# Rotating the keys of a cross-attention kernel: the exchanged rows added by accumulating transfers of GpSimd's queue, and the key operations in a new order

**Trace summary.** The page is one execution under the profiler, slowest core; times in us unless marked ns, Lnnn a source line. Parts: engine busy times, 40 slices in busy tenths (PEclk is TensorE's granted clock), DMA queues, the critical chain, the costliest instruction groups (busy, mean ns, idle before and its releaser), DMA issues.

```text
span 532.3 us, 7171 instructions
## 1 busy us (share of the span) xinstructions
PE 467.5 (88%) x2540; PEld 289.0 (54%) x2540; DVE 426.1 (80%) x710; ACT 230.3 (43%) x320; POOL 35.7 (7%) x46
## 2 busy tenths in 40 slices
PE   0567789898989989898989899898989779999997
PEld 0556455454554545554545545455545356788875
DVE  5967988797988888887979888888879744768876
ACT  1457526446364545464463645454644421443000
POOL 4744600000000000000000000000000000000000
PEclk9769899999999999999999999999999799999999
DMA  8801021111211210131112112101101260000011
GB/s 188 240 18 41 1 64 55 23 40 39 83 39 42 79 41 25 36 95 27 41 38 83 39 42 80 41 25 36 40 22 41 55 223 17 25 0 2 1 39 40
DMA packets 36274, 28.00 MB, mean 53 GB/s; under 512 B 16744, under 2 KB 30064, under 8 KB 36240
## 3 DMA queue, kind: packets, MB, share of 16 engines
q1 hardware_dynamic: 36064, 27.43, 18.7%
q0 software_dynamic: 176, 0.14, 0.2%
HBM read 17.98 MB, written 1.11 MB: 36 GB/s over the span
## 4 chain that ended last, share of the span: by engine, by line
PE 55%; DVE 24%; ACT 6%; issue 6%; SPq 3%; POOL 3%; DMA 3%; ACTq 0%; DVEq 0%
PE psum L983 12%; PE psum L996 11%; PE psum L1123 8%; DVE psum_acc L700 8%; DVE probs L692 7%; ACT probs L470 6%; PE psum L944 5%; PE psum L967 4%; PE psum L927 4%; PE psum L1032 3%; PE psum L1005 3%; PE psum L1039 2%; DVE k_sin L655 2%; DVE k_rot L661 2%; DVE k_rot L656 2%
## 5 line engine op out<-in xcount | busy, mean ns | idle before, releaser
L470 ACT ACTIVATE probs<-psum 128x1024 f32<-128x1024 f32 x128 | 127.8, 1029 | 61.2 <-PE psum L983 61.2
L692 DVE TENSOR_SCALAR probs<-probs 128x1024 f32<-128x1024 f32 x128 | 89.6, 701 | 64.2 <-ACT probs L470 64.1
L996 PE MATMUL psum<-probs,v_sb 128*64 128x512 f32 x512 | 125.4, 611 | 0.0
L700 DVE TENSOR_TENSOR psum_acc<-psum_acc,probs 128x1024 f32<-128x1024 f32 x96 | 118.0, 1230 | 3.3
L983 PE MATMUL psum<-q_hi,k_hi 64*128 64x512 f32 x256 | 59.2, 458 | 31.2 <-DVE k_lo L665 27.1
L451 ACT CAST k_hi<-k_rot 128x512 fp32r<-128x512 f32 x32 | 19.8, 619 | 125.9 <-DVE k_rot L661 125.8
L983 PEld LDWEIGHTS psum<-q_hi,k_hi 64*128 64x128 f32 x256 | 24.5, 187 | 89.5 <-DVE k_lo L665 40.3
L996 PEld LDWEIGHTS psum<-probs,v_sb 128*64 128x64 f32 x512 | 31.3, 137 | 53.9 <-issue 45.2
L983 PE MATMUL psum<-q_hi,k_lo 64*128 64x512 f32 x256 | 51.6, 398 | 0.0
L983 PE MATMUL psum<-q_lo,k_hi 64*128 64x512 f32 x256 | 51.5, 398 | 0.0
L967 PE MATMUL psum<-wv_h,ctxT_h 128*128 128x256 f32 x128 | 39.4, 307 | 0.0
(11 more groups left out here) (139 smaller groups left out, 689.3 us busy)
## 6 DMA issues: line engine op xcount, KB each, us to landing
k_swap<-k_sin SPq DMA_DIRECT2D x128, 64.0 KB, 2.0
rden_b<-rden_scratch SPq DMA_DIRECT2D x32, 128.0 KB, 2.8
attn_T<-in_ctx_dram SPq DMA_DIRECT2D x4, 512.0 KB, 6.9
wqk_raw<-in_L_xattn_Wq_dram SPq DMA_DIRECT2D x8, 256.0 KB, 3.3
wqk_raw<-in_L_xattn_Wkv_dram SPq DMA_DIRECT2D x8, 256.0 KB, 3.5
wv_raw<-in_L_xattn_Wkv_dram SPq DMA_DIRECT2D x8, 256.0 KB, 3.7
W_nat<-in_L_ffn_W_dram SPq DMA_DIRECT2D x1, 2048.0 KB, 11.0
x_sb<-in_x_dram SPq DMA_DIRECT2D x2, 512.0 KB, 4.7
```

The lines of the kernel that those rows point to most:

```text
L470: nc.scalar.activation(probs[:, c % P_SLOTS, :, :], scores[c % 2], ACT.Exp, scale=SCALE).then_inc(exp_done, 1)
L692: nc.vector.tensor_scalar(chunk(c), chunk(c), E_MIN, E_MAX, ALU.max, ALU.min).then_inc(clipped, 1)
L700: nc.vector.tensor_tensor(psum_acc[:, u % 2, :], prev, chunk(c), ALU.add).then_inc(summed, 1)
L996: last = nc.tensor.matmul(o_ps[head_rows(h), :], v_sb[:, u // 2 % 2, j, at + h * DHEAD:at + (h + 1) * DHEAD], probs[:, c % P_SLOTS, h, :], ...
```

**Timings so far.**

- median of 3 runs: 534.53 us (534.49 to 534.69)
- profiled execution: 534.38 us
- its span, first to last instruction: 532.3 us
- TensorE's mean granted clock: 0.978
- busy share TensorE, VectorE, ScalarE, GpSimd: 88%, 80%, 43%, 7%

**Reference program.**

```
x: (2, 512, 256)   context: (2, 1024, 256)   16 heads of 64
lat = layer_norm(layernorm(x));  ctx = layer_norm(context)
q = lat @ Wq;  k, v = split(ctx @ Wkv)
x1, x2 = k[..., :32], k[..., 32:]
k = concat([x1 * cos - x2 * sin, x2 * cos + x1 * sin])
attn = softmax(clip(q @ k^T / 8, -11, 11))
x = x + (attn @ v) @ Wo + bo
x = x + moe(layernorm(x), wg, W, b)        # top-1 routing, capacity 128
```

**Patch.** The transfers L268 leave SyncE's queue, and `k_swap` goes. GpSimd issues them instead, and they add their rows to `k_rot` in place (`accum_op=ALU.add`). VectorE's `rope_sum` goes. `high_k` waits for the transfers themselves. On GpSimd the transfers of unit 0 stand between the `low_turned` of the first batch and those of the second, all others behind the bias sums. On ScalarE and VectorE the casts and subtractions of the keys stand in other places.

```diff
@@ gpsimd
+            def add_swapped(w, half):
+
+                pool.wait_ge(k_terms, 2 * (HALVES * w + half + 1))
+                for r in range(4):
+                    to, of = slice(32 * r, 32 * r + 32), slice(32 * (r ^ 1), 32 * (r ^ 1) + 32)
+                    pool.dma_start(k_rot[to, half, :], k_sin[of, half, :], accum_op=ALU.add).then_inc(k_swapped[half], 16)
...
             for g in range(TURNS):
                 low_turned(0, g)
+            for half in range(HALVES):
+                add_swapped(0, half)
             for g in range(CTX_TURNS):
                 low_turned(1, g)
...
+            for w in range(1, UNITS):
+                for half in range(HALVES):
+                    add_swapped(w, half)
@@ scalar
             def high_k(w, half):
-                act.wait_ge(k_summed, HALVES * w + half + 1)
+                act.wait_ge(k_swapped[half], 64 * (w + 1))
...
-                    if jj == 2 and w < UNITS:
-                        high_k(w, 0)
-                    if jj == 3 and w < UNITS:
-                        high_k(w, 1)
                     if c < ST * UNITS:
                         exp_scores(c)
...
                     if jj == 0 and w < UNITS:
                         high_q(w)
+                    if jj == 1 and w < UNITS:
+                        high_k(w, 0)
+                    if jj == 3 and w < UNITS:
+                        high_k(w, 1)
@@ vector
-            def rope_sum(w, half):
-                dve.wait_ge(k_swapped[half], 64 * (w + 1))
-                dve.wait_ge(k_terms, 2 * (HALVES * w + half + 1))
-                nc.vector.tensor_tensor(k_rot[:, half, :], k_rot[:, half, :], k_swap[:, half, :], ALU.add).then_inc(k_summed, 1)
...
+                    if jj == 2 and w < UNITS:
+                        low_k(w, 0)
                     if c < ST * UNITS:
                         clip_and_sum(c)
-                    if jj == 2 and w < UNITS:
-                        low_k(w, 0)
-                    if jj == 3 and w < UNITS:
-                        low_k(w, 1)
...
                         if jj == 1:
                             rope_terms(w, 1)
-                            rope_sum(w, 0)
-                        if jj == 2:
-                            rope_sum(w, 1)
+                        if jj == 3:
+                            low_k(w, 1)
```

More of the change, by code:

```diff
@@ L96, in xattn_moe_kernel @@
         k_sin = sb("k_sin", [PART, HALVES, BANK])
-        k_swap = sb("k_swap", [PART, HALVES, BANK])
         o_raw = sb("o_raw", [PART, 2, N])
@@ L179, in xattn_moe_kernel @@
         q_done, q_high, q_split = sem("q_done"), sem("q_high"), sem("q_split")
-        k_done, k_terms, k_summed = sem("k_done"), sem("k_terms"), sem("k_summed")
+        k_done, k_terms = sem("k_done"), sem("k_terms")
         k_swapped = [sem(f"k_swapped_{half}") for half in range(HALVES)]
@@ L259, in load_v @@
                 sp.dma_start(wv_raw[:, :, :], Wkv_v[:, :, 1, cols]).then_inc(wv_loaded, 16)
[L261 to L268, removed]
             def turn_sums(u):
@@ L299, in _ @@
             load_v(1)
-            for half in range(HALVES):
-                swap_keys(0, half)
             for u in range(UNITS):
@@ L307, in _ @@
                     load_v((u + 3) // 2)
-                if w < UNITS:
-                    swap_keys(w, 0)
-                else:
+                if w == UNITS:
                     sp.wait_ge(q_done, UNITS)
@@ L316, in _ @@
                     turn_sums(u - 1)
-                if w < UNITS:
-                    swap_keys(w, 1)
                 if u > 0:
@@ L714, in _ @@
             stats_again(1)
-            rope_sum(0, 0)
             normalise_x_again(1)
-            rope_sum(0, 1)
             low_k(0, 0)
```

**Predicted.** TensorE was taken as the bound, apart from its wait for `low_k`. Terms -1.1 - 1.6 - 24.5 - 0.5 = -27.7 us took the profiled 534.38 to 506.7, the median to 506.8 us; 8 in 10 range 502 to 521.

**Outcome.** The kernel now needs 4.6% less time.

The changed kernel takes **510.05 us** (median of four runs, 507.07 to 513.27) against 534.61 (534.49 to 535.31) for the kernel before beside it: ratio 0.954, 95% interval 0.948 to 0.960. The prediction was 506.8 us with a range of 502 to 521. The profiled execution took 510.5 us, its span is 508.5 against 532.3: 23.8 us less, where the sum forecast 27.7.

The account below looks back on a forecast made before the run.

Parts of the forecast that it names:

- (a): Prologue: cast of half 1 of the keys comes 1.1 us earlier; four GpSimd subtractions queued behind the issues stay hidden.
- (b): First unit: its wait of 1.61 us goes, -1.6 us.
- (c): Attention loop: 13 units shrink from 24.41 to 22.53 us without the wait, -24.5 us.
- (d): Last unit with keys and end: `wo_sb` load 2.8 us earlier, TensorE's wait 6.5, lower clock costing 2.3; together -0.5 us.
- What bounds the kernel: Attention loop: away from the one wait for `low_k`, a unit is bound by TensorE, 22.53 us.
- The cause of the wait: Attention loop: `low_k` stands behind an exponential, its clip and running sum; that exponential waits behind a cast for VectorE's late sum.
- L: Time from end of the key products to landing of the fourth accumulating transfer: 5.4 us, nothing lost up to 6.9.
- issues above 1 us: Profile after, GpSimd's queue: transfer issues this long would show the prediction wrong; 0.73 us per issue was assumed.
- Partial gain: Attention loop: transfers land between 6.9 and 9.3 us after the products, about 519 us; chance 0.16.
- the slower rival: GpSimd cannot issue while VectorE works, transfers land 10.3 us after the products, about 557 us; chance 0.12.
- the new bound: Attention loop: GpSimd's issues hold VectorE up to 23.4 us per unit, gain per unit halves, about 518 us; chance 0.08.
- The rule: GpSimd's transfer issues are blocked while VectorE takes both port pairs; two clips among four issues would make landing 6.8 us.

Follow-up runs that it names:

- repeat: The changed kernel run again without any edit, to see where its runs differ: 509.44 us.
- experiments 1 and 2: Against the kernel before: first, the new order alone, copies on SyncE and sums on VectorE, 512.05 us; second, accumulating transfers alone in the old order, 513.62 us.
- experiment 3: Changed kernel with each accumulating transfer split into two of half the columns: 541.75 us, ratio 1.011 to the kernel before.
- experiment 7: Changed kernel with GpSimd's four subtractions behind the first unit's issues moved to VectorE, behind the first unit's `low_k`: 506.23 us.
- experiment 5: Loads of `wo_sb` and the gate's weights issued one unit earlier on SyncE: 501.97 us in the changed kernel, 501.00 in the kernel with the order alone.

**Why the prediction came near, and where it missed.**

The terms of the sum against two profiles of the changed kernel:

| term | forecast | first profile | repeat |
|---|---|---|---|
| (a) and (b), up to the second unit | -2.7 | -0.2 | +1.2 |
| (c), 13 units | -24.5 | -25.3 | -25.3 |
| (d), last unit and end | -0.5 | +1.7 | -0.2 |
| span | -27.7 | -23.8 | -24.4 |

- **What bounds the kernel** held: without the wait a unit is as long as TensorE's work, 22.47 us (forecast 22.53).
- **The cause of the wait** was half told. The prediction followed the chain through the late exponential, but it priced both edits as one; experiments 1 and 2 show two delays in series, either of which may go. Nothing in the sum depended on it, but whoever wanted only one of the edits would have been misled: the loop owes the transfers 0.19 us per unit, 2.5 us in all (22.66 against 22.47).
- **L** was 5.4 in the forecast and 5.3 to 6.0 in the loop. The landing was taken as 3.2 and is 3.1; the issues were taken as 0.73 and run at 0.8 to 1.0 (four in 3.14 to 4.04 us). The single records of the issues are longer, 1.36 in the median, and issues above 1 us were a sign named for being wrong; but the records overlap, and L counts the group. Partial gain and the slower rival needed L above 6.9, which a unit reached only with eight issues (experiment 3); the new bound did not come either, VectorE's 19.1 to 19.6 us being near the forecast's 19.2.
- **The rule** of the Trainium skill, "SBUF — State Buffer", section "Who interferes with whom", on issues blocked by VectorE put L at an estimated 6.8, 1.4 us up for two clips. The trace bears out a smaller part: the group of issues with two clips beside it took 4.04 us, the shortest group 3.14 (beside one clip), so 0.9 at most.
- **(a) is the step that failed.** It said that the cast of half 1 comes 1.1 us earlier and that four subtractions behind the issues are hidden. The first is nearly so: the cast is at 48.52 in the first profile and at 48.29 in the repeat, where the earlier trace rows has 49.06. The second is wrong. In the kernel before the subtractions lay apart, between other work (the earlier trace rows shows the last); behind the issues they run one after the other, beside VectorE's small operations on the statistics of the second half, which wait for them. The normalising ends at 52.46 instead of 48.43, TensorE's transposes wait for it, and the first score starts at 54.26 (52.00 in the repeat) instead of 50.41. That is 5 us later than (a) had it, and by luck only half of it reaches the second unit: before, TensorE then waited 3.15 us for the exponential of the first chunk, and in the first profile 0.76. With the subtractions elsewhere it starts at 49.30 (experiment 7), the second unit at 73.76, 2.8 us earlier than before: the -2.7 that (a) and (b) had forecast. The same section of the Trainium skill's "SBUF — State Buffer", "Who interferes with whom", which the prediction read for the issues alone, also says that a VectorE instruction with two operands in SBUF contends with a GpSimd instruction that reads SBUF, and that such contention is an exclusive lock. The rows agree that VectorE waits: 0.16 became 2.44 and ended with the subtraction. An operation with one operand in SBUF (L584, 1.88 us) was held up as well. VectorE before, and TensorE's transposes in the changed kernel:

```profile
45.48 0.16 DVE L574 TENSOR_TENSOR rs_b<-rs_b,var 128x4 f32<-128x4 f32 x1
...
46.08 2.35 DVE L591 TENSOR_SCALAR probs<-probs,mv,rstd 128x256 f32<-128x256 f32 x4
```

```profile
52.51 1.82 PE L888 MATMUL psum<-ident,probs 128*128 128x128 f32 x8 [3.78 <-DVE probs L587]
```

- **(d)** was right in its parts, with a wide scatter. The load was issued 2.9 us earlier in its unit (forecast 2.8), the wait was 8.3 and 6.6 (6.5), the lower clock followed and cost 2.5 us (2.3: 16 products in 6.2 instead of 3.7 us). In the first profile the load took 7.7 us to its first use, in the repeat 6.0 and before 5.7; that is 1.7 of the 1.9 us between the two columns. What I had not asked is why the load stands where it does; experiment 5 shows that the transfer had no need to wait for the spreading, and that its place costs 8 us in the faster kernel.

**What to carry to other kernels.**

When a product waits for a chain of several late steps, compare the overrun with the delay of each step before rebuilding all of them: here either of two edits took out nearly all of it, and the second paid 0.2 us per unit. Work that is pushed back on an engine's queue is hidden only if nothing on another engine shares with it what it meets there; list what lies beside it at its new time, small operations too. And after a loop has been shortened, look at the loads that were just in time for the old one: the one here cost 8 us, a third of what the change gained, and went with a change of place in a queue.

**What was not expected of the hardware.**

- A VectorE operation on 128x4 values, 0.16 to 0.23 us by itself, took up to 4.45 us in the repeat of the changed kernel, where GpSimd's subtractions follow its issues; beside eight or sixteen issues alone it kept its time:

```profile
41.38 4.45 DVE L584 TENSOR_SCALAR var<-mv 128x4 f32<-128x4 f32 x1
...
42.18 4.84 POOL L342 TENSOR_TENSOR ctxT_l<-psum_acc,ctxT_h 128x512 fp32r<-128x512 f32 x2
```

- An issue of an accumulating transfer on GpSimd costs 0.8 us at both sizes tried: eight of 64 KB took 6.45 us in the opening, sixteen of 32 KB took 12.99.
- The clock fell, to 0.50 to 0.75 in the mean over the next 6.2 us, behind each wait for `wo_sb` of 4.5 us or more (seven profiles); behind the wait of 3.3 us for `low_k` it fell in one profile (0.53) and not in another (1.00). The length of the wait alone does not tell: in the first unit it fell behind one of 2.85 us (the repeat, 0.52) and not behind one of 3.48 (the changed kernel with the early load, 1.00).
